# Delta rule with two places for triangles and inverses, key rows and turned rows in alternate units

### What is the reference?

```python
def step(W, inp):                     # one token, for each batch row and head; W is 64 x 64
    q_t, k_t, v_t, b_t = inp
    pred = jnp.einsum('bhij,bhj->bhi', W, k_t)
    err = v_t - pred
    W_new = W + b_t[..., None, None] * jnp.einsum('bhi,bhj->bhij', err, k_t)
    o_t = jnp.einsum('bhij,bhj->bhi', W_new, q_t)
    return (W_new, o_t)
...
logits = flat @ router_w.T            # first mixture
topk_scores, topk_idx = jax.lax.top_k(logits + router_bias, TOPK)
topk_scores = jax.nn.softmax(topk_scores, axis=-1)
```

### Which lines change?

d_G and d_XI get a second place each, and pairs take them in turn; for the room, d_PT and d_UW have one place now and no longer two. The waits on the places follow: an inverse's triangles wait for the inverse two pairs earlier, and the identity's DMA has two semaphores. Key rows wait for d_bm (the updates that read the old rows) where they waited for d_out. In d_order the key rows of pair m + 1 go into the odd units, the turned rows and blocks of pair m into the even ones behind 13 and 16 empty steps; the first two orderings of blocks, of back and of the parts are moved too. In c_experts routing's steps stand at pairs 1, 2, 3, 5, 6 where they stood at 2 to 6 (block 0's stay). f_wh shares a semaphore with d_wh.

```diff
@@ -28,7 +28,7 @@
     "f_yb": ("b_mg", 16), "f_bz": ("b_st", 32),
     "f_lt": ("a_mz", 1), "f_lg": ("a_vz", 4), "f_oh": ("a_out", 4), "f_ctp": ("a_add", 4), "f_m": ("a_on", 16),
     "f_bm": ("a_oc", 16), "f_xm": ("a_pv", 64),
-    "d_x1": ("b_kv", 6), "d_btm": ("b_kt", 6), "xr_E": ("xr_A", 4), "xr_F": ("xr_B", 4),
+    "d_x1": ("b_kv", 6), "d_btm": ("b_kt", 6), "xr_E": ("xr_A", 4), "xr_F": ("xr_B", 4), "f_wh": ("d_wh", 3),
 }
 
 
@@ -1248,7 +1248,7 @@
             if b and p:
                 for _ in range(1 if p < 5 else 3):
                     next(rest, None)
-            if 1 < p < 7:
+            if p in ((1, 2, 3, 5, 6) if b else (2, 3, 4, 5, 6)):
                 next(route, None)
             if b > 1 and p == 1:
                 turned()
@@ -1371,8 +1371,8 @@
         d_KT = [rD.take(f"d_KT{k}", 2048).rearrange("p (a n) -> p a n", a=4) for k in range(2)]
         rD = Room(nc, 26020)
         d_L = [rD.take(f"d_L{k}", 2048).rearrange("p (i n) -> p i n", i=32) for k in range(2)]
-        d_G = rD.take("d_G", 1024).rearrange("p (t s) -> p t s", t=32)
-        d_XI = rD.take("d_XI", 1024).rearrange("p (s t) -> p s t", s=32)
+        d_G = [rD.take("d_G0", 1024).rearrange("p (t s) -> p t s", t=32)]
+        d_XI = [rD.take("d_XI0", 1024).rearrange("p (s t) -> p s t", s=32)]
         d_tmp = rD.take("d_tmp", 256)
         r0 = Room(nc, 0)
         d_AT = [r0.take(f"d_AT{k}", 1024).rearrange("p (c a n) -> p c a n", c=8, a=2) for k in range(2)]
@@ -1383,8 +1383,11 @@
         d_sb, d_f = r0.take("d_sb", 128).rearrange("p (b x) -> p b x", b=4), r0.take("d_f", 32)
         rD = Room(nc, 32420)
         d_QT = [rD.take(f"d_QT{k}", 1024).rearrange("p (a n) -> p a n", a=2) for k in range(2)]
-        d_PT = [rD.take(f"d_PT{k}", 1024).rearrange("p (i n) -> p i n", i=16) for k in range(2)]
-        d_UW = [rD.take(f"d_UW{k}", 2048).rearrange("p (i n) -> p i n", i=16) for k in range(2)]
+        rD = Room(nc, 35492)
+        d_PT = rD.take("d_PT", 1024).rearrange("p (i n) -> p i n", i=16)
+        d_G.append(rD.take("d_G1", 1024).rearrange("p (t s) -> p t s", t=32))
+        d_XI.append(rD.take("d_XI1", 1024).rearrange("p (s t) -> p s t", s=32))
+        d_UW = rD.take("d_UW", 2048).rearrange("p (i n) -> p i n", i=16)
         d_S = [rD.take(f"d_S{k}", 1024).rearrange("p (c a n) -> p c a n", c=8, a=2) for k in range(2)]
         d_OT = [rD.take(f"d_OT{k}", 1024).rearrange("p (a n) -> p a n", a=2) for k in range(2)]
         d_X1 = rD.take("d_X1", 512).rearrange("p (i n) -> p i n", i=16)
@@ -1507,7 +1510,7 @@
         def d_rows_scalar(a, m):
             e, b, KV = a.e, m // 2, d_KV[m % 3]
             a.wait_ge("b_out", 4)
-            a.wait_ge("d_out", 2 * m - 4)
+            a.wait_ge("d_bm", 2 * m - 4)
             a.wait_ge("d_wl", 3)
             for c in range(4):
                 n = 4 * m + c
@@ -1602,9 +1605,11 @@
 
         def d_blocks_vector(v, m, half):
             v.wait_ge("d_lc", m + 1)
-            v.wait_ge("d_inv", m)
+            v.wait_ge("d_inv", m - 1)
+            if m:
+                v.wait_ge("c_dm", 12)
             r = slice(16 * half, 16 * half + 16)
-            v.e.transpose(d_G[:, :, r].rearrange("p t s -> p s t"),
+            v.e.transpose(d_G[m % 2][:, :, r].rearrange("p t s -> p s t"),
                           d_L[m % 2][:, :, 32:64][:, :, r].rearrange("p t s -> p s t")).then_inc(sem("d_gt"), 1)
 
         def d_back_vector(v, m, half):
@@ -1613,7 +1618,7 @@
             v.wait_ge("d_um", 8 * m)
             r = slice(16 * half, 16 * half + 16)
             v.e.transpose(d_XB[:, :, 32:64][:, :, r].rearrange("p i t -> p t i"),
-                          d_XI[:, :, r].rearrange("p s t -> p t s")).then_inc(sem("d_xt"), 1)
+                          d_XI[m % 2][:, :, r].rearrange("p s t -> p t s")).then_inc(sem("d_xt"), 1)
 
         def d_back_scalar(a, m):
             a.wait_ge("d_xt", 2 * m + 2)
@@ -1623,8 +1628,10 @@
             last.then_inc(sem("d_xe"), 1)
 
         def d_inverse_sync(s, m):
-            s.wait_ge("d_xt", 2 * m)
-            dma(s.e, "d_gr", d_XI.rearrange("p s t -> p (s t)"), io["eye32"])
+            if m:
+                s.wait_ge("c_dm", 12)
+            s.wait_ge("d_xt", 2 * (m - 1))
+            dma(s.e, f"d_gr{m % 2}", d_XI[m % 2].rearrange("p s t -> p (s t)"), io["eye32"])
 
         def d_first_vector(v):
             yield
@@ -1664,18 +1671,18 @@
             yield
 
         def d_inverse_gpsimd(p, m):
-            e = p.e
-            p.wait_ge("d_gr", 16 * (m + 1))
+            e, G, XI = p.e, d_G[m % 2], d_XI[m % 2]
+            p.wait_ge(f"d_gr{m % 2}", 16 * (m // 2 + 1))
             p.wait_ge("d_gt", 2 * m + 2)
             for t in range(31, 0, -1):
                 n = 32 - t
                 tm = d_tmp[:, 0:t * n].rearrange("p (s t) -> p s t", s=t)
-                a = d_G[:, t, 0:t].unsqueeze(2).broadcast_to([128, t, n])
-                x = d_XI[:, t, t:32].unsqueeze(1).broadcast_to([128, t, n])
+                a = G[:, t, 0:t].unsqueeze(2).broadcast_to([128, t, n])
+                x = XI[:, t, t:32].unsqueeze(1).broadcast_to([128, t, n])
                 p.wait_own()
                 e.tensor_tensor(tm, a, x, ALU.mult).then_inc(*p.step())
                 p.wait_own()
-                z = d_XI[:, 0:t, t:32]
+                z = XI[:, 0:t, t:32]
                 last = e.tensor_tensor(z, z, tm, ALU.subtract)
                 if t > 1:
                     last.then_inc(*p.step())
@@ -1687,7 +1694,7 @@
             e, m, b, j = t.e, u // 2, u // 4, u % 2
             w = 512 * (m % 2) + 256 * j
             KV, KT, L, X = d_KV[m % 3], d_KT[m % 2], d_L[m % 2], d_XE[u % 2]
-            Q, P, U, x = d_QT[j], d_PT[j], d_UW[j], d_XS[b % 2]
+            Q, P, U, x = d_QT[j], d_PT, d_UW, d_XS[b % 2]
 
             def values(k):
                 bk = ringD.take(t, ("dv", u, k), 1, "d_v", 2 * u + k + 1)
@@ -1830,7 +1837,7 @@
             yield
             for k in range(4):
                 a.wait_ge("d_um", 4 * u + k + 1)
-                copy(e, d_UW[j][:, 4 * k:4 * k + 4, :],
+                copy(e, d_UW[:, 4 * k:4 * k + 4, :],
                      PS[:, bank["du", u, k], :].rearrange("p (i n) -> p i n", i=4)).then_inc(sem("d_u"), 1)
                 yield
             yield
@@ -1878,7 +1885,7 @@
             yield
             v.wait_ge("d_ptm", u + 1)
             for par in range(2):
-                e.tensor_tensor(d_PT[j][:, 8 * par:8 * par + 8, :], PS[:, bank["dp", u, par], :].rearrange("p (i n) -> p i n", i=8),
+                e.tensor_tensor(d_PT[:, 8 * par:8 * par + 8, :], PS[:, bank["dp", u, par], :].rearrange("p (i n) -> p i n", i=8),
                                 d_mu.unsqueeze(1).broadcast_to([128, 8, 64]), ALU.mult).then_inc(sem("d_pt"), 1)
                 yield
             for _ in range(4):
@@ -1985,27 +1992,32 @@
             yield from normalize(v, xb(b), 1e-5, "xr_D", fine=True)
 
 
-        D_LATE = {5: 0, 9: 1, 12: 2}
-
-        def d_order(lane, chain, prep, keys, late, first, attend, split, last_c, back, blocks, route, hidden, parts):
-
-
-            weave((last_c(lane), 18), (prep(lane, 0), 17), (later(8, blocks(lane, 1)), 24))
+        D_LATE = {4: 0, 8: 1, 12: 2}
+
+        def d_order(lane, chain, prep, keys, rows, turn, late, first, attend, split, last_c, back, blocks, route, hidden, parts):
+
+
+
+            weave((last_c(lane), 18), (prep(lane, 0), 17), (later(2, blocks(lane, 1)), 24))
             cross = e_stream(lane, first, attend)
             for u in range(16):
+                m = u // 2 + 2
                 streams = [(chain(lane, u), 9)]
-                if u % 2 and u // 2 + 2 < NH:
-                    streams.append((later(4, blocks(lane, u // 2 + 2)), 24))
-                if u % 2 == 0 and u < 12:
+                if u == 0:
+                    streams.append((keys(lane, 2), D_KEYS))
+                if u == 1:
+                    streams.append((later(1, blocks(lane, 2)), 24))
+                if u % 2 == 0 and u < 14:
                     streams.append((later(20, back(lane, u // 2 + 1)), 24))
-                if u == 13:
-                    streams.append((back(lane, 7), 24))
                 if u + 1 < 16:
                     streams.append((prep(lane, u + 1), 17))
-                if u % 2 == 0 and u // 2 + 2 < NH:
-                    streams.append((keys(lane, u // 2 + 2), D_KEYS))
-                if u in (3, 7):
-                    streams.append((later(20, parts(lane, u // 4 + 2)), 24))
+                if u % 2 and m + 1 < NH:
+                    streams.append((rows(lane, m + 1), D_ROWS))
+                if u % 2 == 0 and 2 < m < NH:
+                    streams.append((later(13, turn(lane, m)), 30))
+                    streams.append((later(16, blocks(lane, m)), 24))
+                if u in (2, 6):
+                    streams.append((later(16, parts(lane, u // 4 + 2)), 24))
                 if u in D_LATE:
```

(9 more changed lines are left out.)

### What does the profiler show before the change?

The page is one execution under the profiler, slowest core; times in us unless marked ns, Lnnn a source line. Parts: engine busy times, 40 slices in busy tenths (PEclk is TensorE's granted clock), DMA queues, the critical chain, the costliest instruction groups (busy, mean ns, idle before and its releaser), DMA issues.

```text
span 1780.6 us, 41478 instructions
## 1 busy us (share of the span) xinstructions
PE 1520.4 (85%) x17892; PEld 793.7 (45%) x17892; DVE 1217.6 (68%) x2341; ACT 914.3 (51%) x1268; POOL 674.5 (38%) x708
## 2 busy tenths in 40 slices
PE   4888867799999999999987888778988899798985
PEld 1222222233334333433422544567777778565542
DVE  6878775777775776567454667766676776465676
ACT  1676664477675776577575333345554544233220
POOL 1110010256554655466474103476555676000000
PEclk9898998899999999999999999999999999769998
DMA  4000002222332322223120100000000001100000
GB/s 148 1 1 1 1 1 80 69 77 77 89 95 56 90 69 69 69 85 83 55 69 14 62 1 1 13 3 15 16 15 15 15 3 54 43 2 1 1 13 12
DMA packets 32408, 70.63 MB, mean 40 GB/s; under 512 B 5329, under 2 KB 7057, under 8 KB 31969
## 3 DMA queue, kind: packets, MB, share of 16 engines
q1 hardware_dynamic: 32224, 67.98, 13.2%
HBM read 47.45 MB, written 20.51 MB: 38 GB/s over the span
## 4 chain that ended last, share of the span: by engine, by line
PE 49%; DVE 26%; POOL 12%; issue 6%; ACT 6%; DMA 1%; SPq 0%; DVEq 0%; ACTq 0%; POOLq 0%
PE ps L159 47%; POOL d_XI L1679 6%; POOL d_tmp L1676 6%; DVE a_MX L371 4%; DVE b_mx L802 3%; PE ps L221 1%; DVE b_VL L749 1%; DVE st L165 1%; POOL b_EL L874 1%; DVE sq L200 1%; DVE st L191 1%; DVE d_G L1607 1%; ACT d_XE L162 1%; DVE X L197 1%; DVE a_QS L165 1%
## 5 line engine op out<-in xcount | busy, mean ns | idle before, releaser
L874 POOL TENSOR_TENSOR b_EL<-b_X,b_EH 128x1024 f16<-128x1024 f32 x160 | 341.3, 2134 | 310.7 <-ACT b_EH L162 310.7
L802 DVE TENSOR_REDUCE b_mx<-ps 128x2 f32<-128x666 f32 x256 | 217.0, 848 | 100.1 <-PE ps L159 99.9
L856 ACT ACTIVATE b_X<-ps 128x1024 f32<-128x1024 f32 x160 | 163.8, 1024 | 134.4 <-PE ps L159 133.5
L1676 POOL TENSOR_TENSOR d_tmp<-d_G,d_XI 128x31 f32<-128x31 f32 (+15 forms) x248 | 130.7, 527 | 201.2 <-DVE d_G L1607 182.4
L162 ACT ACTIVATE b_EH<-b_X 128x1024 f16<-128x1024 f32 x160 | 169.1, 1057 | 27.9 <-PE ps L159 16.7
L408 ACT ACTIVATE a_E<-ps 128x1024 f32<-128x1024 f32 x128 | 131.2, 1025 | 97.2 <-PE ps L159 96.9
L371 DVE TENSOR_REDUCE a_MX<-ps 128x2 f16<-128x1024 f32 x128 | 155.4, 1226 | 36.1 <-PE ps L159 35.9
L159 PE MATMUL ps<-b_M,b_S 128*128 128x512 f16 (+1 forms) x768 | 177.6, 385 | 2.0 <-ACT b_X L856 2.0
L1679 POOL TENSOR_TENSOR d_XI<-d_XI,d_tmp 128x31 f32<-128x31 f32 (+15 forms) x248 | 140.6, 567 | 19.4
L159 PE MATMUL ps<-b_Hk,b_Hq 64*128 64x333 f16 x512 | 82.7, 320 | 39.9 <-DVE b_mx L802 35.4
L390 POOL TENSOR_TENSOR a_QS<-a_QS,a_MR 128x512 f16<-128x512 f16 x16 | 18.5, 1157 | 251.4 <-ACT a_MR L162 251.4
(11 more groups left out here) (316 smaller groups left out, 3300.6 us busy)
## 6 DMA issues: line engine op xcount, KB each, us to landing
b_S<-s_xk SPq DMA_DIRECT2D x48, 336.0 KB, 6.3
b_M<-s_xq SPq DMA_DIRECT2D x48, 256.0 KB, 5.0
s_xk<-b_Hk SPq DMA_DIRECT2D x16, 336.0 KB, 2.2
s_xk<-b_Lk SPq DMA_DIRECT2D x16, 336.0 KB, 2.5
s_xq<-b_Hq SPq DMA_DIRECT2D x16, 256.0 KB, 2.0
s_xq<-b_Lq SPq DMA_DIRECT2D x16, 256.0 KB, 2.0
d_XI<-eye SPq DMA_DIRECT2D x8, 512.0 KB, 3.9
f_w<-f_w SPq DMA_DIRECT2D x1, 2048.0 KB, 8.6
```

The source lines that it names most:

```text
L802: v.e.tensor_reduce(out, PS[:, bk:bk + 2, 0:333], AX, ALU.max).then_inc(sem("b_mx"), 1)
L856: a.e.activation(b_X[k % 2], PS[:, bk:bk + 2, :], ACT.Exp, scale=0.125).then_inc(sem("b_ex"), 1)
L874: last = p.e.tensor_tensor(b_EL[k % 6], b_X[k % 2], b_EH[k % 6], ALU.subtract)
L1676: e.tensor_tensor(tm, a, x, ALU.mult).then_inc(*p.step())
```

### What were the times without the change?

| | |
|---|---|
| median of 3 runs | 1783.67 us |
| the profiled execution's own time | 1782.38 us |
| its span | 1780.6 us |
| TensorE matmul busy | 1520.4 us (85%) |
| VectorE busy | 1217.6 us (68%) |
| ScalarE busy | 914.3 us (51%) |
| GpSimd busy | 674.5 us (38%) |
| mean granted TensorE clock | 0.945 |
| both operations of the inverse, 248 of each | 130.7 and 140.6 us |

### What was predicted before the run?

TensorE's own work, 46 to 48 us a pair, was to become the bound. From 1783.7 us, 20 us of idle time and 3 us for first blocks and last inverse came off, giving about 1761 us, range 1743 to 1780.

### Did it help?

Change in run time: -0.47%.

The kernel after took 1779.76 us in the median of 14 runs (1771.23 to 1785.19); the kernel before, on the same chips, 1786.97 us in the median of 14. The ratio is 0.9953 (0.9931 to 0.9975 with 95%): faster by about 8.4 us, where about 23 were forecast. The profiled execution took 1774.4 us, with a span of 1772.5 us.

What follows compares the result with a forecast made beforehand.

Steps and rivals of the forecast that it cites:

- The step that failed: Delta rule: half of TensorE's 6.3 us idle time a pair goes, about 3 us, over six and a half pairs 20 us.
- One reading: Delta rule before the change: TensorE waited 7.3 us for triangles in five pairs, which the change should remove.
- The small term: Delta rule's ends: first ordering of blocks 6 of 24 steps sooner, last inverse no longer ending a chain; 3 us together.
- The strongest way to the other side: Delta rule: VectorE delivers state's steps later, 1.5 us more waiting in each of seven pairs, nothing won; 1794 us; slower 0.07.

### Why was the prediction wrong?

Right: in the kernel before a loop through GpSimd's inverse set the pace of the pairs, not TensorE. With half of every inverse left out, that kernel took 1736.27 us beside 1787.59, and a pair 48.1 instead of 53.2 us; with nine small operations of VectorE left out in each pair instead, which lightened VectorE just as much (167 and 166 us busy in five pairs), a pair stayed at 53.1 us. Right too: the change cuts that loop. VectorE's waits for an inverse fell from 31.8 to 3.1 us between 1100 and 1500 us.

The step that failed: half of TensorE's 6.3 us of idle time in a pair was to go, 3 us a pair and 20 us in all. The kernel became 8.4 us faster, not 23. TensorE's idle time fell by 0.5 us a pair (32.0 to 29.5 us in five pairs), and the pairs became no shorter: five pairs of the middle took 266.1 us before and 268.4 after, as TensorE's busy time was 4.8 us longer at a granted clock of 0.97 and not 0.99. The idle time had been rightly put down to the inverse: with halved inverses it fell from 32.0 to 10.1 us in the old order. But what the new order would put on the engines in its place was only counted as work, which does not change, and not as places in a queue. One reading misled too: of the 7.3 us that TensorE waited for triangles "in five pairs", 6.0 were a single wait ahead of the five pairs, and 1.3 us stood in them.

**The main cause of the outcome is that in the middle the new order put other waits in the place of those that the open loop removed, so that only the last inverse's wait was won.** With halved inverses in both kernels the old order takes 48.1 us a pair and the new one 51.2: 3.1 us a pair is the price of the order, 2.3 us of it idle time of TensorE. What opening the loop gave can be read by the same pairs of runs: halving the inverses is worth 266.1 - 240.5 = 25.6 us over five pairs in the old order and 268.4 - 256.0 = 12.4 us in the new, so 13.2 us no longer hang on the inverse, and 256.0 - 240.5 = 15.5 us were paid for it. That 13.2 - 15.5 gives the -2.3 us measured is arithmetic, not a further proof. In TensorE's idle time alone, without the clock, it is 14.0 us that no longer hang on the inverse against 11.5 us paid. The lengths are of one trace each; the kernel before, the one with only its last inverse halved and the one with only the new places took 266.1, 265.4 and 265.3 us, so the two large terms are far above such differences and their balance of 2.3 us is not.

Where it was paid can be seen in one pair of the kernel after, at the end of the even unit, where triangles, blocks, transitions and the way back now meet. VectorE in order of time (start, length, operation, idle time before it and what ended it):

```profile
1301.23 1.16 DVE L1612 STREAM_TRANSPOSE d_G<-d_L 128x512 f32<-128x512 f32 x1 [1.65 <-ACT d_L L162]
1302.28 1.10 DVE L1899 TENSOR_TENSOR d_AT<-d_id,ps 128x192 f32<-128x192 f32 x4
...
1304.70 1.22 DVE L1620 STREAM_TRANSPOSE d_XE<-d_XI 128x512 f32<-128x512 f32 x1
1305.82 1.16 DVE L1612 STREAM_TRANSPOSE d_G<-d_L 128x512 f32<-128x512 f32 x1
1306.88 1.10 DVE L1911 TENSOR_TENSOR d_QT<-d_QT,ps 128x384 f32<-128x384 f32 x2
1307.91 1.20 DVE L1620 STREAM_TRANSPOSE d_XE<-d_XI 128x512 f32<-128x512 f32 x1
```

ScalarE behind it:

```profile
1309.14 2.12 ACT L162 ACTIVATE d_XE<-d_XE 32x1024 f32<-32x1024 f32 x2 [6.54 <-DVE d_XE L1620]
1311.29 1.08 ACT L162 ACTIVATE d_OT<-ps 128x512 f32<-128x512 f32 x2
```

and TensorE behind both:

```profile
1302.91 1.15 PE L159 MATMUL ps<-d_PT,d_UW 64*64 64x64 f32 x56 [1.35 <-DVE d_AT L1899]
...
1311.94 0.82 PE L159 MATMUL ps<-d_XS,d_wq 128*128 128x512 f16 x3 [2.25 <-ACT d_OT L162]
```

Three queues stand one behind the other here. VectorE stands 1.65 us for ScalarE's copy of the triangles before the first transpose of the blocks, with the transitions behind it. TensorE's next products do not read the transitions, but in the program's ring of five PSUM banks they take the bank that the transitions are read out of, and wait 1.35 us for it. Then VectorE needs both transposes of the inverse, with the second transpose of the blocks and a subtraction between them, before ScalarE may copy the inverse, and ScalarE stands 6.54 us for that with the copy of the outputs behind it; TensorE waits 2.25 us for what this copy frees. None of these waits is for GpSimd to end an inverse; all come from the order in which VectorE and ScalarE take the blocks, the transitions and the way back. A second part of the pace is VectorE's work beside GpSimd's. With the nine small operations of the key rows' normalisation left out, the middle of the kernel after takes 261.6 instead of 268.4 us, where the same edit gave 0.8 us before; with halved inverses it takes 256.0, although VectorE waits only 0.9 us for an inverse there. How TensorE's remaining waits share between this and the order was not taken apart.

The small term: 3 us were put on the earlier first blocks and the last inverse together. In the traces of before and after the stretch up to the end of the second unit measured 1.4 us and that of the last inverse 8.9 us. The last inverse was mis-sized: VectorE's wait for it was 7.8 us, where it was 4.3 us in a pair of the middle (21.3 us in five). With the last inverse alone halved, the kernel before took 1772.43 us beside 1787.59 (ratio 0.9895 to 0.9953). In the five test kernels in which the last inverse comes in time (this one, two more with halved inverses, the new order with one place each, and the kernel after without the nine small operations) the last stretch took 39.9, 40.8, 40.8, 42.5 and 43.6 us, in the kernel after 39.1. Where VectorE still waits for it, the stretch took 48.0 us in the kernel before, 48.1 in two others with its order, and 46.9 with the blocks put back into the odd units. So the last inverse is worth some 4 to 9 us. TensorE's idle time splits the two groups, 6.5 to 9.0 us against 11.1 to 12.5 us. Its busy time doesn't: it goes with the granted clock, which was 0.84 in two of the kernels in which the inverse comes in time, with 35.6 and 35.8 us busy, against 35.7 us before. So the 3.3 us of idle time are the inverse's, and of the 5.6 us of busy time it isn't shown how much is.

The strongest way to the other side was half of the truth. It had nothing won in the middle and 1.5 us more waiting in each pair for the state's steps. Nothing was won there; but the pairs grew by 0.5 us and not by 1.5, and the waits for the state's steps fell, from 13.5 to 7.6 us, while it was the transitions and the outputs that came late. That something was won all the same, at the end, it had not. Neither part of the change does it alone: the new order with one place each came to 0.9984 of the kernel before (0.9963 to 1.0005), the places with the old order to 0.999 (0.997 to 1.001), both together to 0.9953. Routing's steps and the earlier first blocks were not tried by themselves. The 1.4 us up to the end of the second unit do not size them, because the kernel with only its last inverse halved was 4.0 us ahead at the same point, where it is still the kernel before.

### What carries over to other kernels?

When a loop of several engines sets the pace, cutting it wins only down to the next bound, and the new order of the queues is part of that bound: before crediting idle time back, write down what stands behind each moved instruction in its engine's queue, and what it has to wait for there. To split such a change, shorten the disputed work in both kernels; the difference that is left is the price of the order. And look at the last pass through a loop by itself: here its wait was 7.8 us against 4.3 us in the passes before it, and it made nearly the whole gain of the change.

### What did the runs show of the hardware?

Small operations of VectorE that read two tensors from SBUF took up to 2.8 times as long while GpSimd ran its inverse. The middle of the kernel before, groups of VectorE's instructions by form (busy time, mean ns of one):

```profile
L1571 DVE TENSOR_TENSOR d_KV<-d_KV,d_f 128x512 f32<-128x512 f32 x20 | 17.1, 891 | 0.2
L1583 DVE TENSOR_TENSOR d_L<-ps,d_ml 128x512 f32<-128x512 f32 x20 | 12.7, 681 | 2.6 <-PE ps L159 2.4
...
L165 DVE SCALAR_TENSOR_TENSOR d_zb<-d_za,d_z 128x64 f32<-128x64 f32 x15 | 9.4, 625 | 0.5
```

and with the inverses halved, where the normalisation falls into the time in which GpSimd stands:

```profile
L1571 DVE TENSOR_TENSOR d_KV<-d_KV,d_f 128x512 f32<-128x512 f32 x20 | 12.9, 686 | 0.2
L1583 DVE TENSOR_TENSOR d_L<-ps,d_ml 128x512 f32<-128x512 f32 x20 | 12.9, 686 | 17.7 <-PE ps L159 17.7
...
L165 DVE SCALAR_TENSOR_TENSOR d_zb<-d_za,d_z 128x64 f32<-128x64 f32 x15 | 3.4, 225 | 0.5
```

625 against 225 ns for 128x64, and 891 against 686 ns for the scaling of the keys, while d_L, which reads one of its operands from PSUM, took 681 and 686 ns. Some operations with a single input grew as well: the clamp at L1559 took 456 against 198 ns, the transposes of d_XI hardly, 1236 against 1221 ns. The Trainium skill, page "SBUF — State Buffer", section "Who interferes with whom", has an operation of VectorE with two inputs in SBUF and one of GpSimd that reads SBUF share a pair of ports as an exclusive lock, so that the one that comes second waits for the other's whole instruction. The trace fits it: what is added to an operation of 0.225 us is 0.4 us, less than one whole operation of GpSimd's (0.527 and 0.567 us on average before), and the form with an operand in PSUM adds nothing.

The granted clock of TensorE fell to 0.50 in the 7 us behind a stretch of 5 us in which it was busy for 0.87, and it was still 0.72 in the 7 us after those. The Trainium skill, page "TensorE: Matmul & The Clock Gate", section "What's actually happening", names 1.2 GHz as the level behind idle time; this trace agrees. That the hole alone did this is not shown: with the last inverse halved, and so without the hole, the clock was 0.64 from 1527 to 1535 us, where TensorE was busy for 6.65 of 8 us, behind 8 us in which it was busy for 7.26.
